# A four-layer graph network on one core: one gathered tile in sixty fetched row by row from SyncE instead of by GpSimd

## The chip, the cores and the metric

The kernel runs on 1 core of one Trainium2 chip. The metric is the device time of one execution in microseconds (us).

## What is computed

A graph has 12,500 nodes with 32 features each and 200,000 directed edges, sorted by destination. Four layers follow each other, each on the layer-normed and rectified features, each added to its input. Every one of them needs, for each edge, the feature row of the edge's source node, and a sum over the edges of each destination:

```python
# layer 0 (once)
summed = segment_sum(x[edge_src], edge_dst);  neigh_mean = summed / max(cnt, 1)
out = relu(concat([x, neigh_mean]) @ W + b)
# layer 1: six steps
eh = relu(e_feat @ en1_w.T + en1_b); w_e = (eh @ en2_w.T + en2_b).reshape(-1, 32, 32)
for _ in range(6):
    msg = einsum('ei,eio->eo', out[src], w_e)
    agg = segment_sum(msg, dst) + conv_bias
    h = gru_cell(relu(agg), h);  out = h
# layer 2 (once)
m = relu(node_feat[src] + edge_feat);  out = (1 + eps) * node_feat + segment_sum(m, dst)
# layer 3 (once)
out = segment_sum(dis[row] * w * dis[col] * x[row], col)
```

So the edges are swept nine times: once for layer 0, six times for layer 1, once each for layers 2 and 3. `x[src]` is a gather of 200,000 rows of 128 bytes from a table in device memory, and it is done anew in each sweep, since the table has changed.

## The kernel before

The 200,000 edges are cut into 1,563 tiles of 128 edges, and ten tiles (`GT`) make a group; there are 157 groups (`G`), the last one shorter. `dense_sweep(kind, ...)` is one sweep, with `kind` 0 to 3 for the layer; kind 1 runs six times (a loop of three over two sweeps). All loops over groups are unrolled in the program, and each engine has a stream of its own. Semaphores set the order between them: `wait(eng, s, v)` waits until semaphore `s` has reached `v`.

GpSimd runs the gathers and nothing else in a sweep: for each group ten indirect DMAs (L1075), one for each tile, which fetch the 128 rows named by a column of `src_idx` into one of four group buffers (`xg`; in kind 0 a part of `gb`). The one thing it waits for is `e_s1`: group `g` is gathered once group `g - 4`, whose buffer it takes, has been summed.

In kind 1 VectorE spreads each gathered tile (`xm`, L1106), TensorE multiplies it with the hidden edge features `ehg` (L1265), ScalarE moves the product to `gb` (L1438), and TensorE combines and sums it; the sums of a group leave through ScalarE into `cp`. In the other kinds TensorE sums the gathered rows directly (L1324).

SyncE's stream has, for each step `s`, three parts. `features(s + 1)` issues the load of the edge features of the next group (L1024 in kind 0, L1027 in kind 1; kind 3 has none). `store(s - lag)` waits for the sums of an earlier group (`e_cp`, three groups back in kind 1, one in the others), loads the group's first node number from `gbase_i` into a register (L1036), and stores the sums at that address (L1037):

```python
first_node = sp.value_load(gbase_i[0:1, g:g + 1], min_val=0, max_val=N)
sp.dma_start(table[bass.ds(first_node, WIN), :], cp[:, b, 0:DW]).then_inc(e_st[b], 16)
```

In about one step of six a chunk of finished nodes is loaded (L1053) and another written back (L1063 or L1060). There are two `ehg` buffers, so `features(s + 1)` can be issued once group `s - 1` has been summed, and TensorE can't begin group `s + 1` before that load has landed.

Of the kernel before, what the change touches and what calls it, by code (L numbers as in the profile page):

```python
# [20 lines left out]
EDGES = 128  # L21
# [12 lines left out]
NCH = 25  # L34
CB = 4
CN = P * CB
PAD_DST = 1 << 20
WIN = 128
EPS = 1e-5
# [7 lines left out]
def bass_gnn(nc, x, srcg, src_t, dst_t, dst_rows, ef_e, ef_t, w0, b0, lin0, lin0_b, en1, en1_b,  # L47
# [3 lines left out]
    with ExitStack() as ctx:  # L51
# [909 lines left out]

        c_sum = sb("c_sum", [P, 2, CB, D + 2])
        c_agg = sb("c_agg", [P, 2, CB, D])
        c_rz = sb("c_rz", [P, 2, CB, 2 * D])
# [9 lines left out]
        def n_tiles(g):  # L976
            return T_REAL - GT * (G - 1) if g == G - 1 else GT

        def gathered(g):

            return 16 * sum(n_tiles(k) for k in range(g % 4, g + 1, 4))

        def in_chunk(t, c):
            return t[:, CB * c:CB * c + CB, :]
# [1 line left out]
        def dense_sweep(kind, feat_in, feat_out):  # L986
# [31 lines left out]
            with nc.Block() as block:  # L1018
                @block.sync
                def _(sp):  # L1020
                    def features(g, b):
                        if kind == 0:
                            wait(sp, e_hp, g - 1)
                            sp.dma_start(eft[0:2 * D, b, :], ef_t[g, :, :]).then_inc(e_ef[b], 16)  # L1024
                        if kind == 1:
                            wait(sp, e_s1, g - 1)
                            sp.dma_start(ehg[:, b, :], ehid[g, :, :]).then_inc(e_ld[b], 16)  # L1027
                        if kind == 2:
                            wait(sp, e_hr, g - 1)
                            sp.dma_start(ehg[:, b, 0:GT * D], ef_e[g, :, :]).then_inc(e_ld[b], 16)  # L1030

                    def store(g):
                        b, n = g % 2, g // 2
                        sp.wait_ge(e_cp, g + 1)
                        wait(sp, e_st[1 - b], (n + b) * 16)
                        first_node = sp.value_load(gbase_i[0:1, g:g + 1], min_val=0, max_val=N)  # L1036
                        sp.dma_start(table[bass.ds(first_node, WIN), :], cp[:, b, 0:DW]).then_inc(e_st[b], 16)  # L1037

                    features(0, 0)
                    for s in range(last_step + 1):  # L1040
                        if s + 1 < G:
                            features(s + 1, (s + 1) % 2)
                        if 0 <= s - lag < G:
                            store(s - lag)
                        c = chunk_at(s, -1)
                        if c is not None:
                            last = sums_for(c) - 1
                            sp.wait_ge(e_st[last % 2], 16 * (last // 2 + 1))
                            if kind < 2:
                                wait(sp, n_tr, n_turn * (c - 2) + 1)  # L1050
                            else:
                                wait(sp, n_pre, c - 1)
                            sp.dma_start(c_sum[:, c % 2, :, :] if kind == 0 else c_agg[:, c % 2, :, :],  # L1053
                                         table[CN * c:CN * c + CN, :].rearrange("(p b) d -> p b d", p=P)
                                         ).then_inc(n_ld[c % 2], 16)
                        c = chunk_at(s, store_at)
                        if c is not None:
                            sp.wait_ge(n_hs, c + 1)
                            if kind == 3:
                                sp.dma_start(out[CN * c:CN * c + CN, :].rearrange("(p b) d -> p (b d)", p=P),  # L1060
                                             in_chunk(xcur, c).rearrange("p b d -> p (b d)")).then_inc(n_fs, 16)
                            else:
                                sp.dma_start(feat_out[CN * c:CN * c + CN, :].rearrange("(p b) d -> p (b d)", p=P),  # L1063
                                             in_chunk(hcur, c).rearrange("p b d -> p (b d)")).then_inc(n_fs, 16)
                    for b in range(2):
                        sp.wait_ge(e_st[b], 16 * len(range(b, G, 2)))
                    sp.wait_ge(n_fs, 16 * NCH)

                @block.gpsimd
                def _(pool):  # L1070
                    for g in range(G):
                        wait(pool, e_s1, g - 3)
                        for j in range(n_tiles(g)):
                            t = GT * g + j
                            pool.indirect_dma_start(out=xe[:, g % 4, j, 0:D], out_offset=None, in_=feat_in[:, :],  # L1075
                                                    in_offset=bass.IndirectOffsetOnAxis(ap=src_idx[:, t:t + 1], axis=0)
                                                    ).then_inc(e_ga[g % 4], 16)
                    for r in range(4):
                        pool.wait_ge(e_ga[r], gathered(G - 4 + (r - G) % 4))  # L1079

                @block.vector
                def _(dve):
# [13 lines left out]
                    def spread(g):  # L1096
                        b, r, nt = g % 2, g % 4, n_tiles(g)
                        wait(dve, e_s1, g - 1)
                        dve.tensor_tensor(onehot[:, b, :].rearrange("p (j w) -> p j w", w=W),
                                          rank_t[:, GT * g:GT * g + GT, None].to_broadcast([128, GT, W]),  # L1100
                                          ps[7][:, None, 0:W].to_broadcast([128, GT, W]), ALU.is_equal).then_inc(e_oh, 1)
                        dve.wait_ge(e_ga[r], gathered(g))
                        for j in range(nt):
                            t = GT * g + j
                            wait(dve, e_pt, t - 3)
                            dve.scalar_tensor_tensor(  # L1106
                                xm[:, t % 4, :].rearrange("p (i w) -> p i w", w=W),
                                ps[7][:, None, 0:W].to_broadcast([128, D, W]), rank_t[:, t:t + 1],
                                xg[:, r, j, :, None].to_broadcast([128, D, W]),
                                ALU.is_equal, ALU.mult).then_inc(e_xm, 1)  # L1110
# [6 lines left out]
                    def messages(g):  # L1117
                        b, r, nt = g % 2, g % 4, n_tiles(g)
                        wait(dve, e_s1, g - 1)
                        if kind == 0:  # L1120
                            dve.tensor_copy(xe[:, r, :, D:D + 1].rearrange("p j o -> p (j o)"),
                                            w_t[:, GT * g:GT * g + GT])
                        dve.tensor_tensor(member[:, b, :, :], ps[7][:, None, 0:WIN].to_broadcast([128, GT, WIN]),  # L1123
                                          dstrel_t[:, GT * g:GT * g + GT, None].to_broadcast([128, GT, WIN]), ALU.is_equal
                                          ).then_inc(e_mat, 1)
                        if kind == 2:
                            dve.wait_ge(e_ga[r], gathered(g))
                            dve.wait_ge(e_hr, g + 1)
                            dve.tensor_tensor(xg[:, r, 0:nt, :], xg[:, r, 0:nt, :],  # L1129
                                              ps[b][:, 0:nt * D].rearrange("p (j d) -> p j d", d=D), ALU.add  # L1130
                                              ).then_inc(e_xm, 1)
                            dve.wait_ge(e_xm, g + 1)
                            dve.tensor_scalar(xg[:, r, 0:nt, :], xg[:, r, 0:nt, :], 0.0, None, ALU.max).then_inc(e_pay, 1)  # L1133
# [118 lines left out]
                def _(pe):  # L1252
# [4 lines left out]
                    def outer(g):  # L1257
# [7 lines left out]
                            pe.matmul(ps[t % 3][:, 0:D * W], lhsT=ehg[:, b, KF * j:KF * j + KF], rhs=xm[:, t % 4, :],  # L1265
                                      start=True, stop=True).then_inc(e_pt, 1)
                        wait(pe, e_sx, g)
                        pe.wait_ge(e_ga[r], gathered(g))
                        for j in range(0, nt, 4):
                            k = min(4, GT - j)  # L1270
                            last = pe.matmul(ps[4][0:D * k, W * j:W * (j + k)],  # L1271
# [44 lines left out]
                    def sums(g):  # L1316
                        b, r = g % 2, g % 4
                        pe.wait_ge(e_mat, g + 1)
                        pe.wait_ge(e_ga[r], gathered(g))
                        if kind == 2:  # L1320
                            pe.wait_ge(e_pay, g + 1)
                        wait(pe, e_cp, g - 1)
# [80 lines left out]
                def _(act):  # L1403
# [84 lines left out]
                    for s in range(last_step + 1):  # L1488
                        if s < G:
# [3 lines left out]
                                outer_out(s)  # L1493
                            if kind == 2:
                                edges_to_psum(s)
                        if kind == 1 and 0 <= s - 1 < G:
                            g = s - 1
                            act.wait_ge(e_cq, g + 1)
# [14 lines left out]
                    if kind == 0:  # L1513
                        for b in range(2):
                            act.wait_ge(e_hs[b], 16 * len(range(b, G, 2)))
            close((*edge_sems, *chunk_sems), e_ga)

        def store_whole(sp, table, n):
            sp.wait_ge(m_st, n)
# [5 lines left out]
        with nc.If(is_dense > 0):  # L1525
            nc.all_engine_barrier()
            srow = sb("srow", [128, 2, SL])
            with nc.Block() as block:
# [25 lines left out]
                def _(sp):  # L1554
                    sp.dma_start(srow[:, 0, :], slotnode0[0:1, 0:128 * SL].rearrange("o (g a) -> (o g) a", a=SL)
                                 ).then_inc(m_ra, 16)
                    sp.dma_start(srow[0:G - 128, 1, :], slotnode0[0:1, 128 * SL:G * SL].rearrange("o (g a) -> (o g) a", a=SL)
                                 ).then_inc(m_ra, 16)
                    sp.wait_ge(e_w1, 2)
                    for j in range(2):  # L1560
                        sp.dma_start(en1_bd[D * j:D * j + D, KF * j:KF * j + KF], en1[:, :]).then_inc(e_w1, 16)
# [289 lines left out]
```

## Time and profile before

| | |
|---|---|
| runs shown (3): median, lowest, highest | 18109.09, 18107.48, 18117.06 us |
| the profiled execution: its own time, its span | 18106.61 us, 18105.1 us |
| GpSimd busy | 73% of the span |
| TensorE busy | 74% |
| VectorE busy, ScalarE busy | 40%, 35% |
| mean granted TensorE clock | 0.838 of full speed |

The busy shares are averages over nine sweeps with different work. Register, branch, semaphore and DMA-issuing instructions aren't counted as busy, so SyncE, which has only those, has no line of its own among the engines; the views by line show its instructions one form at a time.

### The profile page before, as it was taken

The numbers are of one execution on the slowest core, as the hardware profiler recorded it, in microseconds if no ns is written. First come the engines' busy times: TensorE is split into PE (matmuls) and PEld (weight loads), VectorE is DVE, ScalarE is ACT, GpSimd is POOL, SyncE is SP. The second block draws the span as 40 slices with busy tenths as digits, with TensorE's granted clock in tenths as the row PEclk, the third lists the DMA queues.
The fourth block names the chain that finished last, engine by engine and source line by source line (L and its number), as shares of the span: only waits on it lengthen the run. The fifth ranks groups of instructions, "written<-read, shape, count | busy, mean of one in ns | idle before, by whom it ended". The sixth has DMA issues, their size and how long they took to land. (4 is left out here: it accounts for less than half of the span.)

```text
span 18105.1 us, 293742 instructions
## 1 busy us (share of the span) xinstructions
PE 13363.7 (74%) x105838; PEld 9699.6 (54%) x105838; DVE 7286.3 (40%) x14618; ACT 6261.3 (35%) x17806; POOL 13289.3 (73%) x14083
## 2 busy tenths in 40 slices
PE   4777788888888888888888888888888333333333
PEld 4666566565565565655566565556566333333333
DVE  2111255554555455545555455545555222211111
ACT  0111245454454454444455445444455100000000
POOL 5777777776777677767777677767777677777777
PEclk9999999998999899989999899989999555555555
DMA  2333222222222222222222222222222111111111
GB/s 73 83 83 82 75 70 71 68 71 64 71 70 70 65 70 70 70 66 69 70 70 71 64 70 70 69 65 69 70 71 70 33 30 30 30 24 17 16 17 16
DMA packets 926392, 1085.22 MB, mean 60 GB/s; under 512 B 457883, under 2 KB 773734, under 8 KB 924966
## 3 DMA queue, kind: packets, MB, share of 16 engines
q1 hardware_dynamic: 452214, 731.96, 12.9%
q0 software_dynamic: 450144, 231.37, 9.6%
q10 hardware_dynamic: 22608, 102.90, 1.4%
q8 instruction: 892, 14.61, 0.3%
q14 instruction: 534, 4.37, 0.1%
HBM read 919.56 MB, written 145.58 MB: 59 GB/s over the span
## 5 line engine op out<-in xcount | busy, mean ns | idle before, releaser
L1075 POOL DMA_INDIRECT xg<-feat,src_idx x12504 | 11811.5, 945 | 4167.5 <-issue 3870.7
L1265 PE MATMUL bank<-xm,ehg 128*128 128x384 f32 x18756 | 7063.1, 537 | 1498.0 <-DVE xm L1106 1496.9
L1106 DVE SCALAR_TENSOR_TENSOR xm<-bank,rank_t,xg 128x384 f32<-128x384 f32 x9378 | 5425.6, 614 | 3134.6 <-DMA xg<-feat,src_idx 1911.3
L1265 PEld LDWEIGHTS bank<-xm,ehg 128*128 128x128 f32 x18756 | 3856.5, 210 | 4232.9 <-issue 1245.6
L1438 ACT ACTIVATE gb<-bank 128x384 f32<-128x384 f32 x9378 | 4602.3, 492 | 3373.7 <-PE bank L1265 3316.4
L1324 PE MATMUL bank<-xg,gb 128*128 128x32 f32 x6252 | 1390.0, 401 | 2529.0 <-DVE xg L1133 1282.7
L1324 PEld LDWEIGHTS bank<-xg,gb 128*128 128x128 f32 x6252 | 1356.9, 331 | 2576.0 <-issue 2218.7
L1075 POOL DMA_INDIRECT gb<-feat,src_idx x1563 | 1475.2, 944 | 563.9 <-issue 475.7
L1283 PE MATMUL bank<-gb,w 128*32 128x120 f32 x60288 | 1744.7, 268 | 7.8 <-ACT tp L1455 7.8
L1413 ACT ACTIVATE cp<-bank 128x32 f32<-128x32 f32 (+1 forms) x471 | 93.5, 198 | 4488.3 <-PE bank L1331 4473.2
L1446 ACT ACTIVATE sx<-bank 32x36 f32<-32x36 f32 (+1 forms) x3768 | 704.3, 187 | 2536.7 <-PE bank L1294 2503.0
L1283 PEld LDWEIGHTS bank<-gb,w 128*32 128x32 f32 x60288 | 1503.9, 110 | 58.8 <-issue 31.9
L1123 DVE TENSOR_TENSOR gb<-bank,dstrel_t 128x1280 f32<-128x1280 f32 x471 | 695.3, 1482 | 1030.9 <-PE bank L1324 1030.8
L1324 PE MATMUL bank<-gb 128*128 128x34 f32 x3126 | 696.2, 406 | 460.2 <-issue 372.6
L1324 PEld LDWEIGHTS bank<-gb 128*128 128x128 f32 x3126 | 678.8, 331 | 568.6 <-issue 475.7
L1271 PEld LDWEIGHTS bank<-onehot,xg 128*128 128x128 f32 (+1 forms) x5628 | 746.1, 172 | 300.0
L1311 PE MATMUL bank<-en_bd,eft 65*128 65x256 f32 x1570 | 727.7, 650 | 41.0 <-DMA eft<-in_ef_t 41.0
L1271 PE MATMUL bank<-onehot,xg 128*128 128x48 f32 (+1 forms) x5628 | 718.9, 247 | 0.0
L1311 PEld LDWEIGHTS bank<-en_bd,eft 65*128 65x128 f32 x1570 | 501.4, 331 | 172.4 <-issue 41.1
L1129 DVE TENSOR_TENSOR xg<-xg,bank 128x320 f32<-128x320 f32 (+1 forms) x157 | 76.1, 485 | 1181.8 <-DMA xg<-feat,src_idx 1177.8
L1421 ACT ACTIVATE ehg<-bank 128x512 f32<-128x512 f32 (+1 forms) x471 | 213.8, 526 | 706.2 <-PE bank L1311 706.2
L1191 DVE TENSOR_TENSOR c_rz<-bank,bias_ih 125x256 f32<-125x256 f32 x150 | 63.7, 425 | 848.6 <-PE bank L1366 848.6
(176 smaller groups left out, 5453.7 us busy)
## 6 DMA issues: line engine op xcount, KB each, us to landing
ehg<-ehid SPq DMA_DIRECT2D x942, 640.0 KB
xg<-feat,src_idx POOLq DMA_INDIRECT x12504
ehid<-ehg ACTq DMA_DIRECT2D x157, 640.0 KB, 3.0
eft<-in_ef_t SPq DMA_DIRECT2D x157, 160.0 KB, 3.1
ehg<-in_ef_e SPq DMA_DIRECT2D x157, 160.0 KB
gb<-feat,src_idx POOLq DMA_INDIRECT x1563
nodesum<-cp SPq DMA_DIRECT2D x1256, 16.0 KB
feat<-hcur SPq DMA_DIRECT2D x200, 62.5 KB
```

What stands on the lines that cost most here:

```text
L1075: pool.indirect_dma_start(out=xe[:, g % 4, j, 0:D], out_offset=None, in_=feat_in[:, :], in_offset=bass.IndirectOffsetOnAxis(ap=src_idx[:, ...
L1106: dve.scalar_tensor_tensor(xm[:, t % 4, :].rearrange("p (i w) -> p i w", w=W), ps[7][:, None, 0:W].to_broadcast([128, D, W]), rank_t[:, t: ...
L1123: dve.tensor_tensor(member[:, b, :, :], ps[7][:, None, 0:WIN].to_broadcast([128, GT, WIN]), dstrel_t[:, GT * g:GT * g + GT, None].to_broad ...
L1265: pe.matmul(ps[t % 3][:, 0:D * W], lhsT=ehg[:, b, KF * j:KF * j + KF], rhs=xm[:, t % 4, :], start=True, stop=True).then_inc(e_pt, 1)
L1271: last = pe.matmul(ps[4][0:D * k, W * j:W * (j + k)], lhsT=xg[:, r, j:j + k, :].rearrange("p j d -> p (j d)"), rhs=onehot[:, b, W * j:W * ...
L1283: last = pe.matmul(ps[5][D * c:D * c + D, 0:SL], lhsT=w2[:, k + c, :], rhs=gb[:, b, k + c, :], start=(k == 0), stop=(k == D - 4))
L1311: last = pe.matmul(ps[q // 2][:, 2 * KF * (q % 2):2 * KF * (q % 2) + 2 * KF], lhsT=eft[:, b, EDGES * q:EDGES * q + EDGES], rhs=en1_bd[:, : ...
L1324: last = pe.matmul(ps[4 + 2 * b][:, 0:DW], lhsT=member[:, b, j, :], rhs=xe[:, r, j, :], start=(j == 0), stop=(j == n_tiles(g) - 1))
L1413: act.activation(cp[:, b, 0:DW], ps[4 + 2 * b][:, 0:DW], ACT.Copy).then_inc(e_cp, 1)
L1421: last = act.activation(ehg[:, b, 4 * KF * q:4 * KF * q + k], ps[q][:, 0:k], ACT.Relu)
L1438: act.activation(gb[:, b, :, W * j:W * j + W], ps[t % 3][:, 0:D * W].rearrange("p (i w) -> p i w", w=W), ACT.Copy).then_inc(e_g, 1)
L1446: last = act.activation(cols(sx4[rows, b, :]), cols(ps[4][rows, 0:SL]), ACT.Copy)
```

## The change

For 25 of the 157 groups (6, 12, ... 150) GpSimd leaves out one tile, the last of the group's ten. SyncE fetches that tile instead, one row at a time: for each four rows it loads four node numbers from a new table `row_idx` into registers, and then issues four DMAs of one row (128 bytes) each from the feature table into `rows_in`. The 128 rows of the tile for group 6(k + 1) are spread over the six steps 6k to 6k + 5, 24 rows in each of the first five and 8 in the last, and stand in SyncE's stream between `features(s + 1)` and `store(s - lag)`. `rows_in` has four buffers. VectorE copies a complete tile from there into its place in the group's buffer, and whoever reads that group waits for the copy also. The code has room for a second stream on ScalarE, but `n_row_queues` returns 1, so only SyncE's runs. The table `row_idx` is filled once ahead of the sweeps by two transposing DMAs, for which SyncE waits.

```diff
+ROW_PERIOD = 6
+ROWS_A_STEP = 24
...
+        n_row_tiles = (G - 2) // ROW_PERIOD
+        row_idx = sb("row_idx", [n_row_tiles, 2, EDGES], i32)
+        rows_in = sb("rows_in", [EDGES, 2, 4, D])
...
+        def row_tile(g):
+
+            k = g // ROW_PERIOD - 1
+            return k if g % ROW_PERIOD == 0 and 0 <= k < n_row_tiles else None
+
+        def n_row_queues(kind):
+            return 1
+
+        def n_gathers(g, kind):
+
+            return n_tiles(g) - (n_row_queues(kind) if row_tile(g) is not None else 0)
...
+        def gather_rows(eng, q, kind, s, feat_in):
+
+            k, part = divmod(s, ROW_PERIOD)
+            first = ROWS_A_STEP * part
+            if q >= n_row_queues(kind) or k >= n_row_tiles or first >= EDGES:
+                return
+            if part == 0:
+                wait(eng, r_cp[q], k - 3)
+            for e in range(first, min(first + ROWS_A_STEP, EDGES), 4):
+                _, nodes = nc.values_load_multi_w_load_instructions(
+                    row_idx[k:k + 1, q, e:e + 4], engines=(eng.engine,), min_val=0, max_val=N - 1)
+                for i in range(4):
+                    eng.dma_start(rows_in[e + i:e + i + 1, q, k % 4, :], feat_in[bass.ds(nodes[i], 1), :]
+                                  ).then_inc(r_ld[q][k % 4], 16)
+
+        def rows_to_group(dve, g, kind, t):
+
+            k = row_tile(g)
+            if k is not None:
+                for q in range(n_row_queues(kind)):
+                    dve.wait_ge(r_ld[q][k % 4], 16 * EDGES * (k // 4 + 1))
+                    dve.tensor_copy(t[:, g % 4, GT - 1 - q, 0:D], rows_in[:, q, k % 4, :]).then_inc(r_cp[q], 1)
...
                         if s + 1 < G:
                             features(s + 1, (s + 1) % 2)
+                        gather_rows(sp, 0, kind, s, feat_in)
                         if 0 <= s - lag < G:
                             store(s - lag)
...
-                        for j in range(n_tiles(g)):
+                        for j in range(n_gathers(g, kind)):
...
-                        dve.wait_ge(e_ga[r], gathered(g))
+                        rows_to_group(dve, g, kind, xg)
+                        rows_there(dve, g, kind)
+                        dve.wait_ge(e_ga[r], gathered(g, kind))
...
+                    with nc.allow_non_contiguous_dma(reason="one transposed index table"):
+                        for q in range(2):
+                            first = GT * ROW_PERIOD + GT - 1 - q
+                            sp.dma_start(row_idx[:, q, :],
+                                         src_t.rearrange("p t -> t p")[first:first + GT * ROW_PERIOD * (n_row_tiles - 1) + 1:
+                                                                       GT * ROW_PERIOD, :]).then_inc(r_ix, 16)
+                    sp.wait_ge(r_ix, 32)
```

In SyncE's stream of the kernel before, in a kind 1 sweep, one whole step and the next load read as follows (TENSOR_LOAD is the load of a register; the ISA rows are register arithmetic and the check of its bounds; instructions that only move a register or wait aren't listed):

```order
L1036 TENSOR_LOAD gbase_i
L1036 ISA x2
L1037 ISA
L1037 DMA nodesum<-cp 128x32
L1027 DMA ehg<-ehid 128x1280
```

In the changed kernel the same place, from the store of one step to the first four rows of the next, reads (L1086 and L1087 are the former L1036 and L1037, L1077 the former L1027, L1013 and L1016 are `gather_rows`):

```order
L1086 TENSOR_LOAD gbase_i
L1086 ISA x2
L1087 ISA
L1087 DMA nodesum<-cp 128x32
L1077 DMA ehg<-ehid 128x1280
L1013 TENSOR_LOAD row_idx
L1013 ISA x8
L1016 ISA
L1016 DMA rows_in<-feat 1x32
```

The last two rows come four times behind each load, and such a block of a load and four rows comes six times in a full step, ahead of the step's store. SyncE's whole program grows from 4517 to 44526 listed rows.

In GpSimd's stream the gathers of one sweep of kind 1 and what follows them were:

```order
L1069 UNCONDITIONAL_BRANCH
L1075 DMA xg<-feat,src_idx 128x32 x1563
L1018 UNCONDITIONAL_BRANCH
L138 ISA x3
L1069 UNCONDITIONAL_BRANCH
```

and are:

```order
L1120 UNCONDITIONAL_BRANCH
L1126 DMA xg<-feat,src_idx 128x32 x1538
L1068 UNCONDITIONAL_BRANCH
L140 ISA x4
L1120 UNCONDITIONAL_BRANCH
```

It has 25 gathers fewer in each sweep; nothing else in it has moved.

## Rows read from the trace of the kernel before

**Rows 1.** The page, part 5: GpSimd's gathers (busy us, mean ns | idle, ended by).

```profile
L1075 POOL DMA_INDIRECT xg<-feat,src_idx x12504 | 11811.5, 945 | 4167.5 <-issue 3870.7
...
L1075 POOL DMA_INDIRECT gb<-feat,src_idx x1563 | 1475.2, 944 | 563.9 <-issue 475.7
```

**Rows 2.** Waits of GpSimd: us in total, times, longest us.

```profile
POOL gb L1075 <- issue: 475.7, 1561, 0.3
POOL xg L1075 <- POOLq L139: 269.1, 6, 86.2
...
POOL xg L1075 <- PE bank L1271: 23.8, 78, 0.3
```

**Rows 3.** Stretches inside three sweeps (kinds 0, 1 and 3): busy us by engine, clock.

```profile
core 0: us, PE busy (x) PEld busy (x) DVE busy (x) ACT busy (x) POOL busy (x), PEclk, DMA share, GB/s
160.00:2130.00 1970.00, 1498.62 (x5226) 1230.27 (x5225) 328.07 (x733) 265.53 (x727) 1470.68 (x1559) 1.00 0.30 82
2140.00:4100.00 1960.00, 1723.84 (x15440) 1171.04 (x15441) 1022.15 (x2058) 975.68 (x2742) 1473.13 (x1560) 0.93 0.27 69
...
16200.00:18050.00 1850.00, 688.25 (x3265) 656.32 (x3264) 237.13 (x217) 29.56 (x149) 1398.35 (x1483) 0.50 0.12 16
```

**Rows 4.** Waits of SyncE's stream: us in total, times, longest us.

```profile
SPq L1036 <- ACT cp L1411: 9328.0, 934, 19.0
SPq L1036 <- ACT cp L1413: 4696.3, 467, 33.8
```

**Rows 5.** Timeline in kind 1: a group's sums copied, and SyncE's issues behind it.

```profile
4999.88 0.20 ACT L1411 ACTIVATE cp<-bank 128x32 f32<-128x32 f32 x1
...
5000.81 0.34 SPq L1037 DMA_DIRECT2D nodesum<-cp  x1
5001.26 0.32 SPq L1053 DMA_DIRECT2D c_agg<-nodesum  x1
...
5001.62 0.33 SPq L1027 DMA_DIRECT2D ehg<-ehid  x1
...
5012.51 0.43 SPq L1027 DMA_DIRECT2D ehg<-ehid  x1
```

**Rows 6.** Lines 1036 and 1037: duration ns minimum/median/maximum, first and last start us.

```profile
L1036 SPq TENSOR_LOAD <-gbase_i x1413: 262/271/1009, 186.8 to 18091.7; - x177
L1036 SPq FUSED_REGOPS  x1413: 147/152/164, 187.3 to 18092.1; - x177
L1036 SPq SEQ_ASSERT  x1413: 18/18/24, 187.5 to 18092.3; - x177
...
L1037 SPq FUSED_REGOPS  x1413: 37/37/48, 187.5 to 18092.4; - x177
L1037 SPq MOVE nodesum<-cp x1413: 29/29/42, 187.6 to 18092.5; - x177
L1037 SPq DMA_DIRECT2D nodesum<-cp x1413: 332/344/405, 187.7 to 18092.5; - x177
```

**Rows 7.** Timeline of the setup: DMAs of 32 rows (L1561) and one row (L1562).

```profile
115.32 0.33 SPq L1561 DMA_DIRECT2D en_bd<-in_en  x1
115.69 0.28 SPq L1562 DMA_DIRECT2D en_bd<-in_en_b  x1
116.01 0.31 SPq L1561 DMA_DIRECT2D en_bd<-in_en  x1
116.36 0.28 SPq L1562 DMA_DIRECT2D en_bd<-in_en_b  x1
136.52 0.28 SPq L1520 DMA_DIRECT2D feat<-hcur  x1
```

**Rows 8.** Timeline of the setup: a train of 28 small DMAs, first and last.

```profile
32.34 0.42 SPq L219 DMA_DIRECT2D bd_a<-in_w  x1
32.80 0.42 SPq L219 DMA_DIRECT2D bd_b<-in_w  x1
...
44.86 0.42 SPq L223 DMA_DIRECT2D bd_hh<-in_whh  x1
```

**Rows 9.** DMA issues by line: count, KB each, median us to landing.

```profile
bd_a<-in_w SPq DMA_DIRECT2D x4, 4.0 KB, 1.6
```

**Rows 10.** Timeline of the setup: the issue behind 3125 rows of 512 bytes.

```profile
3.44 0.36 SPq L205 DMA_DIRECT2D xcur<-in_x  x1
3.84 19.99 SPq L209 DMA_DIRECT2D bias<-in_b  x1
```

More of the change, by code:

```diff
@@ L960, in store_features @@
             sp.wait_ge(m_st, 16 + n)
+        n_row_tiles = (G - 2) // ROW_PERIOD
+        row_idx = sb("row_idx", [n_row_tiles, 2, EDGES], i32)
+        rows_in = sb("rows_in", [EDGES, 2, 4, D])
+        r_ld = [[sem(f"rows_in{q}{k}") for k in range(4)] for q in range(2)]
+        r_cp = [sem(f"rows_copied{q}") for q in range(2)]
+        r_ix = sem("row_indices_in")
+        row_sems = (*r_ld[0], *r_ld[1], *r_cp)
         c_sum = sb("c_sum", [P, 2, CB, D + 2])
@@ L977, in n_tiles, with gathered, rows_there @@
             return T_REAL - GT * (G - 1) if g == G - 1 else GT
-        def gathered(g):
-            return 16 * sum(n_tiles(k) for k in range(g % 4, g + 1, 4))
+        def row_tile(g):
[5 more added lines that the diff above has]
+            return n_tiles(g) - (n_row_queues(kind) if row_tile(g) is not None else 0)
+        def gathered(g, kind):
+            return 16 * sum(n_gathers(k, kind) for k in range(g % 4, g + 1, 4))
+        def gather_rows(eng, q, kind, s, feat_in):
[17 more added lines that the diff above has]
+                    dve.tensor_copy(t[:, g % 4, GT - 1 - q, 0:D], rows_in[:, q, k % 4, :]).then_inc(r_cp[q], 1)
+        def rows_there(eng, g, kind):
+            k = row_tile(g)
+            if k is not None:
+                for q in range(n_row_queues(kind)):
+                    eng.wait_ge(r_cp[q], k + 1)
         def in_chunk(t, c):
@@ L1078, in _ @@
                     for r in range(4):
-                        pool.wait_ge(e_ga[r], gathered(G - 4 + (r - G) % 4))
+                        pool.wait_ge(e_ga[r], gathered(G - 4 + (r - G) % 4, kind))
                 @block.vector
@@ L1119, in messages @@
                         wait(dve, e_s1, g - 1)
+                        rows_to_group(dve, g, kind, xe)
                         if kind == 0:
@@ L1126, in messages @@
                         if kind == 2:
-                            dve.wait_ge(e_ga[r], gathered(g))
+                            rows_there(dve, g, kind)
+                            dve.wait_ge(e_ga[r], gathered(g, kind))
                             dve.wait_ge(e_hr, g + 1)
@@ L1267, in outer @@
                         wait(pe, e_sx, g)
-                        pe.wait_ge(e_ga[r], gathered(g))
+                        rows_there(pe, g, kind)
+                        pe.wait_ge(e_ga[r], gathered(g, kind))
                         for j in range(0, nt, 4):
@@ L1318, in sums @@
                         pe.wait_ge(e_mat, g + 1)
-                        pe.wait_ge(e_ga[r], gathered(g))
+                        rows_there(pe, g, kind)
+                        pe.wait_ge(e_ga[r], gathered(g, kind))
                         if kind == 2:
@@ L1495, in _ @@
                                 edges_to_psum(s)
+                        gather_rows(act, 1, kind, s, feat_in)
                         if kind == 1 and 0 <= s - 1 < G:
@@ L1515, in _ @@
                             act.wait_ge(e_hs[b], 16 * len(range(b, G, 2)))
-            close((*edge_sems, *chunk_sems), e_ga)
+            close((*edge_sems, *chunk_sems, *row_sems), e_ga)
         def store_whole(sp, table, n):
```

## The prediction

> **What bounds the kernel now.** I read the costliest groups first, then GpSimd's waits, then the busy times inside single sweeps, and last the waits and the timeline of SyncE's stream. The reader is to see one engine that never stops. In a sweep GpSimd's 1,563 gathers take 1475.2 us of work and 475.7 us of gaps that nothing outside caused [rows 1, 2]: (1475.2 + 475.7) / 1563 = 1.248 us a gather, 12.48 us a group, 1951 us a sweep. In all nine sweeps its waits for TensorE come to 23.8 us, in pieces of 0.3 us, and those between sweeps to 269 us in six pieces [rows 2]. TensorE follows: in a kind 1 sweep it is busy 1723.8 of 1960 us [rows 3], 11.0 us a group. SyncE has the most room: it spends 9328 + 4696 us waiting for a group's sums [rows 4], and within about 1.5 us of getting them it has issued all that it has to [rows 5]. So a gather less on GpSimd is worth its 1.248 us, as long as the other engines, SyncE with its new work among them, keep a pace of about 12.3 us a group.
>
> **What is removed.** 25 gathers a sweep, 225 in all: 225 x 1.248 = 281 us. That is all that can be gained, and only if the 128 rows come in time.
>
> **What SyncE gets instead, and its price.** For four rows: a register load, four times register arithmetic with a bounds check, and four times an address calculation and a DMA. This is the sequence that the store of a group's sums already runs, with one register instead of four, and the trace has each of its instructions 1,413 times [rows 6]: load 271 ns, bounds arithmetic 152, check 18, address arithmetic 37, a move 29, DMA 344. They run one after another: from the end of ScalarE's copy at 5000.08 (4999.88 + 0.20) to the DMA at 5000.81 [rows 5] is 0.73 us, the five instructions ahead of the DMA sum to 507 ns, and the rest is five gaps of at most 45 ns; between two DMAs in a row it is 40 ns (5001.26 + 0.32 to 5001.62). I take 42 ns a gap. The DMA of 344 ns carries 128 rows; one of a single row takes 280 ns [rows 7], which I take for a row.
>
> A block of four rows: 271 + 4 x (152 + 18) + 4 x (37 + 29 + 280) + 21 gaps x 42 = 271 + 680 + 1384 + 882 = 3217 ns, 0.80 us a row.
>
> Bounds: the arithmetic ahead of the second to fourth check could cost what the address arithmetic does (37 instead of 152 ns for all four: 2.76 us a block), if the 152 is time spent on the arriving load. And a row's DMA could cost 420 ns, as in the train of 28 small DMAs in the setup [rows 8]: 3.78 us a block. I stay between them: the identical instruction has 147 to 164 ns in 1,413 cases [rows 6], too even for a wait, and 280 ns is the row of the same shape.
>
> **What stands around it.** SyncE's own work in a step: the store, 851 ns and six gaps, 1.10 us; the load of features 0.43 and a gap, 0.47 us [rows 5]; two chunk DMAs in six steps, 0.12 us a step. Together 1.69 us, 10.1 us in six steps.
>
> Six steps need 32 blocks: 32 x 3.217 + 10.1 = 113.0 us. GpSimd needs 6 x 12.48 - 1.25 = 73.6 us for the same six groups. A full step costs SyncE 6 x 3.217 + 1.69 = 21.0 us, the light one 8.1 us; the two buffers of features can't bridge five steps that are each 8 us too long. So SyncE becomes the bound of every sweep. Queued behind its rows are the store of the sums and, one step on, the next `features`; TensorE can't begin a group before those have landed, and GpSimd, four buffers ahead, stops until TensorE has summed a group. In kind 3, which loads no features, the group that needs the fetched tile waits for its last rows, so the pace is the same within the 2.8 us (six times 0.47) that SyncE saves there. The wait for `e_cp` that SyncE has now is over before it gets to it.
>
> **The sum.** The rows of the last tile are issued after 25 such rounds, 25 x 113.0 = 2825 us into a sweep; now group 150, which needs them, is gathered after 151 x 12.48 = 1885 us. Nine sweeps: 9 x 940 = 8460 us. The six groups behind it follow with their gathers partly done ahead; I take 10 us off a sweep, 90 us (bounds 0 and 40 a sweep, the latter three gathers' 37 us in the kinds in which TensorE is fast). The index table: two DMAs of 25 x 128 single numbers, for which SyncE waits in the setup. The nearest row is the load of 3125 runs of 512 bytes, behind which the next issue took 19.99 us, with four other large loads ahead of it [rows 10]; two tables at 20 us from 112.9 on end at 153, and the feature store that waits behind them now goes out at 136.5 [rows 7]: +16 us (bounds 0 and 60). VectorE's 25 copies a sweep and its wait lie in idle time: it is busy 1022 of 1960 us [rows 3]; without that cover they would cost 25 x 0.65 us (the price of one of its operations on a tile, 1022 / 1563) a sweep, 146 us in all.
>
> 18,106.6 (the profiled execution, 2.5 us under the median of the runs shown) + 8460 - 90 + 16 = 26,490 us. I say **26,500 us**, 46% more.
>
> With the low block: 25 x (88.3 + 10.1) = 2460, 9 x 575 = 5175, **23,200 us**. With the high one: 25 x (121.0 + 10.1) = 3278, 9 x 1393 = 12,530, **30,600 us**.
>
> **Where the Trainium skill comes in.** A register load takes 271 ns here [rows 6], and 1009 at most. The Trainium skill ("DMA: Bandwidth & Descriptors", section "Latency and other measured facts") puts a floor of about 600 ns under it; this case's trace differs, and the measurement decides. By the page a block would be 0.33 us longer, an estimate of 9 x 25 x 32 x 0.33 = 2370 us more in the end, 28,900 us.
>
> **Rivals.**
>
> *The rows are hidden, and it gets faster.* If the register instructions lay beside the DMA queue's own work, only the pace of the DMAs would count. In the train of 28 that pace is (44.86 - 32.34) / 27 = 0.464 us [rows 8]; 128 x 0.464 + 10.1 = 69.5 us, under the 73.6 us. Then GpSimd stays the bound and the 281 us come in full: 17,840 us. It decides at (73.6 - 10.1) / 128 = 0.496 us a row. For it: SyncE's idle time [rows 4]. Against it: the trace has the DMA start only when the five instructions ahead of it are over, one by one [rows 5, 6]. 9%. The same page's section "Issuing engines are not separate DMA queues" calls the sequencer's time to issue a DMA usually small beside the DMA itself; that would speak for this rival, and here a row's 128 bytes make it the other way round.
>
> *Rows come one at a time.* If each row had to land before the next is issued, with 1.6 us from issue to landing [rows 9], a round would be 128 x 1.6 + 10.1 = 215 us and the time 18,106.6 + 9 x (5375 - 1885) = 49,500 us. For it: nothing but that all go through one queue. Against it: the DMAs of the train are issued every 0.464 us and land after 1.6 us, so several are under way at once. 4%.
>
> *TensorE's clock falls in the gaps.* TensorE would be busy about 11 us of 18.8, with a pause in each group. In kinds 2 and 3, with 688 of 1850 us busy, the granted clock is 0.50, in kind 0, with 1498.6 of 1970 us, 1.00 [rows 3]. At 0.50 all through a kind 1 sweep it would need 1723.8 x 0.93 / 0.50 = 3206 us, more than the 2825 + 70 of SyncE, and TensorE would be the bound there: six sweeps x 310 = 1860 us more, 28,400 us. Against it: it would then be busy all the time, as it is in the stretches at the full clock. 6%.
>
> **How the numbers follow.** SyncE as the bound at 0.69 to 0.95 us a row: 81%. It gives the time, and with the clock's case the range, 23,200 to 30,600 us; what is left out are the hidden rows (9%), the rows one at a time (4%), and some 6% for a sequence cheaper or dearer than both bounds. Within 0.2% of before (36 us, about what a measurement of this kernel can tell) only lies a row price just under 0.5 us, 1%. Faster 9%, same 1%, slower 90%.
>
> **What the profile of the changed kernel would show.** SyncE's stream without the waits for `cp` of rows 4, and in full steps 24 row DMAs about 0.8 us apart on average with its store every 21 us; on the line of the register load a 271 ns load and four bounds operations of about 150 ns, and row DMAs of about 280 ns. GpSimd with 13,842 gathers of unchanged 0.94 us and several thousand us of waits for TensorE, in pieces of up to tens of us, in place of the 0.3 us ones; TensorE waiting for the loads of `ehg`. Wrong would be: row DMAs under 0.5 us apart, with GpSimd still at 1.248 us a gather without pauses (the first rival); over 1.2 us apart (the second); or a TensorE that is busy throughout at half clock.

## The result: 54% slower, and the profile after

The changed kernel takes 27,899.49 us (median of four runs, 27,893.96 to 27,900.95) against 18,111.58 us before: a ratio of 1.540, with an interval of 1.538 to 1.543. Forecast were 26,500 us, with a range of 23,200 to 30,600 us.

The page of the changed kernel: busy shares (part 1), three lines of the 40 slices (part 2), and the chain that ended last (part 4).

```profile
PE 14335.4 (51%) x105838; PEld 10291.7 (37%) x105838; DVE 7380.0 (26%) x14843; ACT 6262.3 (22%) x17806; POOL 13072.7 (47%) x13858
...
PE   3444566666666656666656656666666322222222
...
POOL 4444444444444444445444444444444444454444
PEclk9999977777777777777777777777777655555555
...
SPq 8%; issue 3%; PE 0%; DMA 0%; DVE 0%; ACT 0%; ACTq 0%; DVEq 0%
SPq L1016 3%; SPq L1013 3%; SPq L1086 0%; SPq L1087 0%; PE bank L1381 0%; DMA c_agg<-nodesum 0%; DVE gb L1177 0%; SPq L1111 0%; SPq L1104 0%; DMA nodesum<-cp 0%; SPq L123 0%; PE bank L1388 0%; ACT cp L1470 0%; DVE tmp L1290 0%; DVE tmp L1292 0%
```

No engine is busy for more than 51% now. The chain, which reaches back through the last sweep only, runs on SyncE's queue, on the two new lines: L1013 (register loads and checks) and L1016 (rows).

GpSimd's gathers and its waits, in the changed kernel (us in total, times, longest us), beside [rows 1, 2]:

```profile
L1126 POOL DMA_INDIRECT xg<-feat,src_idx x12304 | 11618.3, 944 | 12996.1 <-PE bank L1327 6817.8 <-issue 3669.2 <-PE bank L1381 2156.0
...
POOL xg L1126 <- PE bank L1327: 6817.8, 754, 15.7
...
POOL xg L1126 <- PE bank L1381: 2156.0, 122, 50.2
POOL gb L1126 <- PE bank L1381: 1218.9, 99, 33.1
```

A gather costs what it did, 944 ns, and there are 225 fewer. But GpSimd waits 10,193 us for TensorE to free a buffer, where it waited 23.8 us. TensorE in turn now waits in kind 1 for the load of `ehg` that stands behind SyncE's rows (us in total, times, longest us), as forecast:

```profile
PE bank L1320 <- DMA ehg<-ehid: 1935.4, 230, 12.3
```

SyncE's waits for the sums, beside [rows 4]:

```profile
SPq L1086 <- ACT cp L1468: 455.5, 85, 14.0
SPq L1086 <- ACT cp L1470: 144.7, 33, 11.0
```

14,024 us of idle time have become 600. The timeline of SyncE's queue in a kind 1 sweep of the changed kernel shows a full step:

```profile
12009.31 0.42 SPq L1077 DMA_DIRECT2D ehg<-ehid  x1
12011.28 18.38 SPq L1016 DMA_DIRECT2D rows_in<-feat  x24
12030.69 0.39 SPq L1087 DMA_DIRECT2D nodesum<-cp  x1
12031.12 0.43 SPq L1077 DMA_DIRECT2D ehg<-ehid  x1
```

From one load of `ehg` to the next are 21.8 us, and in them 24 rows; 21.0 us were forecast. The new lines, one form at a time (duration ns minimum/median/maximum, first and last start), beside [rows 6]; the third row is that of one kind 1 sweep alone:

```profile
L1013 SPq FUSED_REGOPS  x28800: 147/152/164, 155.8 to 27840.5; - x199
L1013 SPq TENSOR_LOAD <-row_idx x7200: 299/554/1917, 155.0 to 27839.1; - x195
...
L1013 SPq TENSOR_LOAD <-row_idx x800: 301/554/848, 3312.0 to 6285.8; - x160
...
L1016 SPq FUSED_REGOPS  x28800: 37/42/48, 156.9 to 27842.0; - x199
L1016 SPq MOVE rows_in<-feat x28800: 29/29/67, 157.0 to 27842.1; - x199
L1016 SPq DMA_DIRECT2D rows_in<-feat x28800: 207/228/861, 157.0 to 27842.2; - x199
```

The 800 loads of that sweep, with one block of 3.3 us behind the last, give (6285.8 - 3312.0 + 3.3) / 25 = 119.1 us for a round of six groups; 113.0 us were forecast. In kind 3, which loads no features, a round takes 116.3 us by the same count, 2.8 us less, as the prediction said. The bounds arithmetic takes 147 to 164 ns in all 28,800 cases, so it is long in every one of the four places, as taken. The load is 554 ns, twice the 271 taken, and the row's DMA 228 instead of 280.

Inside sweeps of kinds 0, 1 and 3, beside [rows 3]:

```profile
160.00:3300.00 3140.00, 1467.31 (x5222) 1248.70 (x5220) 327.85 (x747) 264.88 (x725) 1447.79 (x1534) 1.00 0.19 52
3320.00:6390.00 3070.00, 1910.19 (x15611) 1279.93 (x15612) 1039.51 (x2093) 978.05 (x2762) 1445.93 (x1532) 0.77 0.18 45
24940.00:27850.00 2910.00, 701.83 (x3320) 668.34 (x3320) 244.01 (x248) 29.70 (x150) 1429.16 (x1515) 0.50 0.08 11
```

In kind 1 TensorE's mean granted clock has fallen from 0.93 to 0.77 of full speed and its busy time has risen from 112 to 122 ns for each recorded matmul, but it fills 62% of the stretch: it isn't the bound.

### The profile page after: what moved, and what is told of

Its sections match the earlier page's. It is cut to its first block and busy times, and to the rows that moved or that the text cites. A ratio compares the mean times of both kernels' runs of the same rounds, so it can differ in the third digit from the quotient of the medians.

```text
span 27899.3 us, 445079 instructions
## 1 busy us (share of the span) xinstructions
PE 14335.4 (51%) x105838; PEld 10291.7 (37%) x105838; DVE 7380.0 (26%) x14843; ACT 6262.3 (22%) x17806; POOL 13072.7 (47%) x13858
## 5 line engine op out<-in xcount | busy, mean ns | idle before, releaser
L1126 POOL DMA_INDIRECT xg<-feat,src_idx x12304 | 11618.3, 944 | 12996.1 <-PE bank L1327 6817.8
L1320 PE MATMUL bank<-xm,ehg 128*128 128x384 f32 x18756 | 7814.6, 582 | 5903.6 <-DVE xm L1159 2311.9
L1320 PEld LDWEIGHTS bank<-xm,ehg 128*128 128x128 f32 x18756 | 4234.5, 231 | 9017.9 <-issue 7040.4
L1159 DVE SCALAR_TENSOR_TENSOR xm<-bank,rank_t,xg 128x384 f32<-128x384 f32 x9378 | 5524.5, 614 | 7340.7 <-PE bank L1320 7047.9
L1339 PE MATMUL bank<-gb,w 128*32 128x120 f32 x60288 | 1921.4, 284 | 7.3 <-ACT tp L1512 7.3
L1339 PEld LDWEIGHTS bank<-gb,w 128*32 128x32 f32 x60288 | 1657.7, 117 | 87.0 <-issue 50.6
L1398 PE MATMUL bank<-ident,c_agg 125*128 125x125 f32 x150 | 63.2, 421 | 1201.4 <-DMA c_agg<-nodesum 1201.4
```

Of the source, the lines that this page charges most:

```text
L1159: dve.scalar_tensor_tensor(xm[:, t % 4, :].rearrange("p (i w) -> p i w", w=W), ps[7][:, None, 0:W].to_broadcast([128, D, W]), rank_t[:, t: ...
L1339: last = pe.matmul(ps[5][D * c:D * c + D, 0:SL], lhsT=w2[:, k + c, :], rhs=gb[:, b, k + c, :], start=(k == 0), stop=(k == D - 4))
```

## Experiments

All changes are against the changed kernel unless it is said otherwise.

**The transfers without the registers.** The row DMAs at fixed addresses:

```diff
-                _, nodes = nc.values_load_multi_w_load_instructions(
-                    row_idx[k:k + 1, q, e:e + 4], engines=(eng.engine,), min_val=0, max_val=N - 1)
                 for i in range(4):
-                    eng.dma_start(rows_in[e + i:e + i + 1, q, k % 4, :], feat_in[bass.ds(nodes[i], 1), :]
+                    eng.dma_start(rows_in[e + i:e + i + 1, q, k % 4, :], feat_in[e + i:e + i + 1, :]
```

> The row DMAs stay, 28,800 of them, but each reads a fixed row (row e for place e of the tile), so the register loads, the bounds arithmetic and the address arithmetic are gone; the values fetched are those of other nodes. Theory (the time of SyncE's own instructions is the bound): 128 DMAs at 0.286 us and 11.9 us of other work make 48.5 us for six groups, and 71.3 us even at the 0.464 us pace of the setup's train; both lie under GpSimd's 73.6 us, so all of the 281 us come in, less some 16 us of setup: 17,840 us. Rival (the small transfers themselves, on one hardware queue, are what is slow): the number of transfers is the same, so about 27,900 us, at any rate well over 20,000.

Measured: 17,840.04 us, a ratio of 0.985 (0.984 to 0.987) to the kernel before. The same number of transfers, here from fixed rows, costs nothing on top of GpSimd's pace, and 268 of the 281 us that 225 gathers are worth come in. The sums are those of other nodes, so this kernel doesn't compute the layers. GpSimd waits for TensorE in pieces of 0.3 us again, SyncE for 3934 + 1936 us of sums, and 24 rows are issued in 7 us:

```profile
POOL xg L1124 <- PE bank L1325: 19.5, 64, 0.3
...
SPq L1084 <- ACT cp L1466: 3934.4, 932, 13.5
SPq L1084 <- ACT cp L1468: 1936.0, 467, 19.6
...
8009.58 7.05 SPq L1014 DMA_DIRECT2D rows_in<-feat  x24
```

So the rival of rows that wait for each other's landing is out, and the number of small transfers isn't what costs. What costs is the register work around them.

**Without the bounds checks.**

```diff
-                    row_idx[k:k + 1, q, e:e + 4], engines=(eng.engine,), min_val=0, max_val=N - 1)
+                    row_idx[k:k + 1, q, e:e + 4], engines=(eng.engine,), min_val=0, max_val=N - 1,
+                    skip_runtime_bounds_check_because="node numbers of the graph")
```

> As the changed kernel, without the bounds check of the loaded node numbers (one register operation of 150 ns and one check of 18 ns, 0.263 us a row with their gaps). Theory: SyncE stays the bound with 119.2 - 128 x 0.263 = 85.5 us for six groups; 28,800 x 0.263 = 7,570 us less, 20,330 us. Rival (transfers): unchanged at 27,900 us. Rival (a clock or TensorE bound): hardly changed.

Measured: 20,437.82 us in the one run, 7,460 us less, within 110 us of the theory. Taking 0.263 us a row off SyncE takes 0.259 us a row off the whole, 28,800 times: nothing else bounds the kernel yet. The rows' addresses still come from registers here, so this also answers for the fixed rows of the run before.

**The same instructions, loads first.**

```diff
+            blocks = []
             for e in range(first, min(first + ROWS_A_STEP, EDGES), 4):
                 _, nodes = nc.values_load_multi_w_load_instructions(
                     row_idx[k:k + 1, q, e:e + 4], engines=(eng.engine,), min_val=0, max_val=N - 1)
+                blocks.append((e, nodes))
+            for e, nodes in blocks:
                 for i in range(4):
```

> As the changed kernel, with the same instructions in another order: in each step all register loads and checks first, then the rows. In the changed kernel a load right behind a row DMA takes 556 ns, one behind a load of features 310 ns. Theory A (a load waits for the row DMA ahead of it): 5,851 loads fall by about 0.246 us, 1,440 us less, 26,460 us. Theory B (a load of four numbers takes 556 ns wherever it stands): 27,900 us, unchanged.

Measured: 25,919.77 us in the one run, 1,980 us less, and the load is 303 ns:

```profile
L1014 SPq TENSOR_LOAD <-row_idx x7200: 293/303/1911, 154.2 to 25856.6; - x195
...
L1019 SPq DMA_DIRECT2D rows_in<-feat x28800: 224/225/855, 163.3 to 25861.0; - x199
```

The forecast of theory A holds: a load right behind a row DMA is slow, one behind a check or a load of features isn't. It gave more than the 1,440 us expected. By the means of all instructions in the two traces, 1,545 us come from the loads and the rest from the instructions and gaps beside them: the first row DMA of a block, 263 ns behind the checks in the changed kernel, is 225 ns here in all blocks but the first of a step.

That the load waits for the row DMA ahead of it, as theory A has it, is not shown, and the trace with fixed addresses speaks against it. There the store's load takes 433 ns (median) also in the 472 cases in which the last row DMA was issued over 5 us before, and 275 ns in the 36 in which a load of features was the last DMA, as long before. So it counts which DMA came last, and not how long ago; why stays open.

**One tile in twelve groups.**

```diff
-ROW_PERIOD = 6
-ROWS_A_STEP = 24
+ROW_PERIOD = 12
+ROWS_A_STEP = 12
```

> As the changed kernel, with one tile in twelve groups and 12 rows a step: 12 tiles a sweep instead of 25. Theory: a step takes SyncE 3 x 3.354 + 1.98 = 12.0 us in kind 1, under the 12.38 us that GpSimd now needs for a group on average, so GpSimd is the bound again and 108 x 1.248 = 135 us are gained, less 16 us of setup and up to 40 us in kind 0, where a step takes 12.7 us: 17,990 to 18,030 us. Rival (row fetches slow GpSimd's gathers or the sums through the shared DMA engines): over 18,110 us.

Measured: 17,979.22 us, a ratio of 0.993 (0.992 to 0.994): faster than before, with the same instruction sequence, and 11 us under the range expected. GpSimd waits for TensorE no more than before the change, and SyncE waits for sums for 2075.5 + 1063.2 us:

```profile
POOL xg L1126 <- PE bank L1327: 18.9, 62, 0.3
...
SPq L1086 <- ACT cp L1468: 2075.5, 389, 13.8
SPq L1086 <- ACT cp L1470: 1063.2, 326, 13.7
```

So the same sequence pays once SyncE's sum fits under GpSimd's.

**A cheaper sequence at the old period.** Loads of eight numbers, all first, without checks:

```diff
-            for e in range(first, min(first + ROWS_A_STEP, EDGES), 4):
+            blocks = []
+            for e in range(first, min(first + ROWS_A_STEP, EDGES), 8):
                 _, nodes = nc.values_load_multi_w_load_instructions(
-                    row_idx[k:k + 1, q, e:e + 4], engines=(eng.engine,), min_val=0, max_val=N - 1)
-                for i in range(4):
+                    row_idx[k:k + 1, q, e:e + 8], engines=(eng.engine,), min_val=0, max_val=N - 1,
+                    skip_runtime_bounds_check_because="node numbers of the graph")
+                blocks.append((e, nodes))
+            for e, nodes in blocks:
+                for i in range(8):
```

> One tile of six groups as in the changed kernel, with all loads of a step first, eight numbers a load, and no bounds checks. From the runs before: a row costs SyncE 0.419 us without its load and checks (address arithmetic 0.077, move 0.063, DMA 0.279), a load of four numbers away from row DMAs 0.338 us. Theory (SyncE's sum against GpSimd's pace decides): if a load of eight costs about 0.4 us, six groups take 128 x 0.419 + 16 x 0.4 + 11.9 = 71.9 us in kind 1, under 73.6 us, so GpSimd is the bound and nearly all of the 281 us come in, with up to 50 us lost in kind 0, whose own work is 15.7 us: 17,840 to 17,900 us. If a load costs by the number (0.68 us for eight), it is 76.4 us: SyncE stays the bound by 2.8 us in six groups, about 630 us more, near 18,470 us. Rival (transfers): far over 18,110 us.

Measured: 18,787.61 us, a ratio of 1.037 (1.036 to 1.038): slower than both cases. The load of eight is the dear one:

```profile
L1014 SPq TENSOR_LOAD <-row_idx x3600: 518/535/2310, 153.8 to 18695.5; - x190
...
SPq L1090 <- ACT cp L1472: 875.5, 301, 13.9
SPq L1090 <- ACT cp L1474: 251.5, 59, 10.8
```

With it SyncE's own work in a kind 1 round is 75.6 us in the trace (64.2 on the row lines, 11.4 on the rest), 2 us more than GpSimd needs. But a round takes 79.1 us: SyncE also waits about 3.5 us a round, most of it for sums. Near the point of balance, then, the sum of its work alone doesn't give the time.

**One tile in seven groups**, 20 rows a step, loads of four numbers first, without checks (the edit of the run above with fours, and `ROW_PERIOD = 7`, `ROWS_A_STEP = 20`).

> One tile of seven groups, 20 rows a step, loads of four numbers all first, no bounds checks: 22 tiles a sweep. Theory: seven groups take SyncE 128 x 0.419 + 32 x 0.338 + 13.9 = 78.3 us, GpSimd 7 x 12.48 - 1.25 = 86.1 us, so GpSimd is the bound with room to spare in kind 0 too, and 198 x 1.248 = 247 us come in less 16 us of setup: 17,880 us. Rival (transfers): over 18,110 us.

Measured: 17,908.61 us, a ratio of 0.989 (0.987 to 0.990). GpSimd is the bound (14.3 us of waits for TensorE in kinds 1 to 3). It is 29 us above the forecast.

**Even shares.** The period of six again, fours, no checks, and the rows dealt out as 24, 20, 20, 24, 20, 20:

```diff
+SHARES = (0, 24, 44, 64, 88, 108, 128)
...
-            first = ROWS_A_STEP * part
+            first = SHARES[part]
...
-            for e in range(first, min(first + ROWS_A_STEP, EDGES), 4):
+            for e in range(first, SHARES[part + 1], 4):
```

> One tile of six groups, no bounds checks, loads of four numbers first (0.338 us each), and the 128 rows dealt out as 24, 20, 20, 24, 20, 20 in place of 24, 24, 24, 24, 24, 8. In the run with loads of eight, the sum of SyncE's work over six steps is about 75 us, 1.5 us more than GpSimd needs, yet a round took some 3.9 us more than GpSimd's, and SyncE waited 1127 us for sums, about 5 us in each light step. Theory (each step has to fit by itself, since SyncE can't work ahead in a light step): the even kernel's sum is 53.6 + 32 x 0.338 + 11.9 = 76.3 us, more than that run's, but no step is light, so it is the bound by 2.7 us a round: 17,840 + 225 x 2.7 = 18,450 us, faster than the 18,788 us of that run. Rival (only the sum counts): 1.2 us a round more than that run, 19,060 us.

Measured: 19,143.99 us, a ratio of 1.057 (1.055 to 1.059). My theory falls: the even kernel is slower, by about what its dearer sum costs (19,060 us by the rival). By the trace SyncE's own work is 77.1 us a round in kind 1 and its waits are 4.0 us, no less than with the light step. So the light step can't be the main cause of the waits.

**Rows a round early.** The kernel with loads of eight, each tile fetched six groups ahead of need:

```diff
-            k = g // ROW_PERIOD - 1
+            k = g // ROW_PERIOD - 2
...
-        n_row_tiles = (G - 2) // ROW_PERIOD
+        n_row_tiles = (G - 2) // ROW_PERIOD - 1
...
-                            first = GT * ROW_PERIOD + GT - 1 - q
+                            first = 2 * GT * ROW_PERIOD + GT - 1 - q
```

> The kernel with loads of eight and no bounds checks, with each tile fetched one round of six groups ahead of the group that needs it: 24 tiles a sweep. In the kernel with loads of eight and in the one with even shares SyncE waits 3.5 to 4.0 us a round for sums in kind 1 although its own work of 75.6 to 77.1 us is longer than GpSimd's 73.6 us. Theory (the group that needs the tile waits for its last rows, and its late sums come back as SyncE's wait): the wait goes, a round of kind 1 takes 64.2 + 11.4 = 75.6 us, 3.5 us less; 24 rounds and six sweeps make 500 us, and the three other sweeps some 100 us: 18,790 - 600 = 18,190 us. Rival (the wait comes from the steps' own order, the store behind the rows): the time stays at 18,790 us, less some 50 us for the one round fewer in each sweep.

Measured: 18,510.94 us, a ratio of 1.022 (1.020 to 1.024): 277 us less than with the rows just in time, where the theory said 600 and the rival 50. VectorE waited 1374.0 us for the rows in the kernel with loads of eight (row below), and has no such line here. By the trace SyncE's waits in a kind 1 round fall from about 3.5 to about 2.1 us. So some two fifths of them came from the group that waits for its last rows. Of the 2.0 us left in one such sweep, 0.9 us stand behind the light step's eight rows; what SyncE still waits for wasn't tried and stays open.

```profile
DVE xg L1029 <- DMA rows_in<-feat: 1374.0, 180, 37.7
```

**A second tile from ScalarE** in layers 2 and 3, on top of the kernel with one tile in seven groups:

```diff
         def n_row_queues(kind):
-            return 1
+            return 2 if kind > 1 else 1
```

> The kernel with one tile of seven groups, and in layers 2 and 3 (kinds 2 and 3) a second tile of the same groups fetched by ScalarE in the same way. ScalarE is busy under 0.3 us a group in kind 3. Theory: a step of ScalarE takes 20 x 0.42 + 5 x 0.34 + about 1 = 11.1 us, under the 12.1 us that GpSimd then needs for a group on average, so GpSimd stays the bound, 44 gathers fewer, 55 us less than one queue: 17,850 us. Rival (the second queue's issues hold up the first's, or ScalarE's sums come late): 17,910 us or more.

Measured: 17,851.21 us, a ratio of 0.986 (0.984 to 0.987), where 17,850 was expected. It leaves GpSimd with 13,825 gathers and no more waits for TensorE than before the change; ScalarE's row DMAs take 222 ns, SyncE's stay at 228. Of the kernels that compute the whole, this one is the fastest, 1.4% under the kernel before.

## Why the prediction was right, and where it was off

*GpSimd is the bound before, and 281 us are all there is to gain.* Shown: with the register work gone and as many transfers kept, 268 us are gained, 17,840 us.

*SyncE becomes the bound, with the sum of its instructions as the pace.* Shown from three sides. Taking 0.263 us a row out took 7,460 us out; moving the loads took 1,980 us out; and spreading the same sequence over twice the groups brought GpSimd's pace back. The path is the one forecast: SyncE's rows, then the loads of `ehg`, TensorE and GpSimd's buffers.

*The size of a round* was the term that was off: 119.1 us in kind 1 for 113.0. By the means of all instructions in the trace a block takes 3.35 us instead of 3.22, and this is two errors against each other. A register load costs 535 ns in the mean, not 271: 32 x 0.264 = 8.4 us a round too little. A row's DMA costs 238 ns in the mean, not 280: 128 x 0.042 = 5.4 us too much. The gaps come to 915 ns a block, 882 were taken: 1.1 us too little. The rest is SyncE's own work and waits, 12.0 us for 10.1, in which the store's register load, now behind row DMAs, is 465 ns (median), not 271. That the block comes within 4% is in part luck: without the dear guess for the row's DMA the forecast would have been about 5.4 us a round lower. Over 225 rounds of 119.2 us in the mean of the nine sweeps that makes 225 x 6.2 = 1,395 us, all but 14 of the 1,409 us between 27,899 and the sum of 26,490.

The load is where the step failed: I took the price of a load of one number that has a load of features as the last DMA ahead of it, for a load of four that stands right behind a row DMA. The four numbers cost little of that (303 ns with the loads first), the place nearly all. [rows 6] already had a maximum of 1009 ns beside the median of 271. The Trainium skill's floor of about 600 ns ("DMA: Bandwidth & Descriptors", section "Latency and other measured facts") is nearer to the 554 ns here than my row was; the trace disagrees with it as a floor, with 303 ns for the same load away from row DMAs and 271 before.

*The index table* was forecast at +16 us and cost nothing: its two DMAs and the wait were over 10 us after their issue at 113.0, and the feature store went out at 136.86, against 136.52 [rows 7].

*The rivals.* Hidden rows: no, at 0.84 us a row (32 x 3.35 / 128), far over the 0.496 us at which it decides; with the cheaper sequence (0.50 us for a row and its share of the load) it came close and still missed at period six. Rows one at a time: out by the first experiment. TensorE's mean granted clock fell, as that rival said, to 0.77 in kind 1, but TensorE was busy for 62% of the stretch and bound nothing; in kind 0, where it was busy for 47%, the clock stayed at 1.00. The Trainium skill ("DMA: Bandwidth & Descriptors", section "Issuing engines are not separate DMA queues") calls the time to issue a DMA usually small beside the DMA. For these rows that is no guide to the cost: with fixed addresses the transfers were hidden entirely, and what the kernel paid for was SyncE's time to issue them, register work included. It isn't that a row's issue outlasts its DMA, as the prediction had it: 0.84 us is still under the 1.6 us from issue to landing in [rows 9]; but the issues follow one another, while several transfers are under way at once.

## What to carry to other kernels

An engine that the profile shows idle has only as much room as its instructions leave, and on a queue the register loads, checks and moves around a DMA count in full, one after another: price the whole sequence, from the line's own forms, against the pace of the bound. Where a sequence is moved to stand behind another instruction, look at the spread of its price as well as the median, since the median belongs to the place it had. Where the two sums come close, leave room: here SyncE lost some 3.5 us a round to waits as well. Work moved off a bound engine pays only in the share that the new engine's step can hold: here one tile in seven groups with a lean sequence gains 1.1%, where one in six with a fat one loses 54%.

## What the runs showed of the hardware

- A register load of SyncE takes 271 ns for one number, 303 ns for four, 535 ns for eight (medians); for four right behind a row DMA 556 ns. A load of one number with a row DMA as the last DMA ahead of it takes 433 ns even over 5 us later, 275 ns with a load of features there (run with fixed addresses). What makes the difference wasn't tried.
- The bounds check of a loaded number (152 and 18 ns with their gaps, 0.263 us) costs nearly as much as the row's DMA.
- Row DMAs of 128 bytes alone go out every 0.3 us (24 in 7.05 us), faster than the 0.464 us of the train of small DMAs in the setup [rows 8]. 28,800 row DMAs beside the gathers left a gather at 944 ns.
